# Reordering hand-written engine streams where attention and feed-forward meet

## The chip, the cores and the metric

The kernel runs on one core of one Trainium2 chip. The metric is the device time of one execution in microseconds (us). Three executions of the kernel before took 1476.2, 1476.34 and 1478.03 us, median 1476.34. The engines are PE (TensorE), DVE (VectorE), ACT (ScalarE), POOL (GpSimd) and SP (SyncE, which issues most DMAs).

## The reference

The program is a small network on 8 sequences of 256 tokens with 128 channels. Parts of it are: a two-layer local transformer that is run twice with the same weights (called site 0 and site 1 below), a dense attention with distance decay between them, then experts, a linear attention and experts again. The change touches the two sites, and one vector of the dense attention that is prepared in site 0. One layer of a site is:

```
h = shift_token(x); q, k, v = split(h @ wqkv)            # 8 heads of 64
q, k = rotary_xpos(l2norm(q) * qs, l2norm(k) * ksc)
o = local_attention(q, k, v)                             # window 64, looks one window back
x = x + o @ wo
h = layernorm(shift_token(x)) * lg + lb
a, g = split(h @ w1 + b1)
x = x + (a * gelu(g)) @ w2 + b2
```

and of the dense attention `alpha = softplus(decay_alpha)`, computed as max(a,0) + ln(1 + exp(-|a|)).

## The kernel before

All activations stay on the chip. A layer has an attention part over 16 tiles of 128 tokens (tile q) and a feed-forward part over 8 blocks of 256 tokens (block b, tiles 2b and 2b+1). Every engine has its own instruction stream, written out by hand: each function below waits on counting semaphores, issues its instructions and increments one. Nothing reorders the streams: an engine that waits holds up all that is written behind it.

The attention pipeline of layer l is `lo0` or `lo1`; `lo.step(q)` on an engine issues what that engine does in step q, for several tiles at once. The functions that the text speaks of:

- PE: `q_proj` (L612), `k_proj` (L606), `q_turn` (L628) and `k_turn` (L636, both transposes), `sims` (L646 and L658, logits), `turn` (L670, transpose of the probabilities), `pv` (L691), `out_proj` (L703), `v_proj` (L620). `out_proj(15)`, of the last tile, waits for `o_ready` of tile 15 (from ACT) and for `x1_done` of tile 14 (from DVE).
- ACT: `exps` (L850), `v_out` (L861), `pt_out` (L831, the copy of turned probabilities), `o_out` (L824, copy of the attention output, gives `o_ready`), `square` (L817), `qk_out` (L839).
- DVE: `rope` (L741, L743), `squares` (L763, L768), `maxima` (L775), `norm` (L752, L755), `result` of the attention (L786, gives `x1_done`).
- POOL: `k_sum` (L906), `q_sum` (L913), `power` (L918 and three small ones), `k_scaled` (L898), in this order for each tile; `k_turn` waits for `k_scaled`.

The feed-forward pipeline is `ff0` or `ff1`. `ff(j)` on PE issues `up(j)` (L974, 12 products), `turned(j+1)` (L960), `down(j-1)` (L986) and `x_turned` (L1000). On ACT it issues `gelu(j)` (three pieces, L1110), `h_out(j+1)` (L1115) and `x_out` (L518 to L521). On DVE it issues `normed(j+1)` (L1049), `act(j)` (three pieces, L1059) with `stats(j+2)` (L1031, L1036) between them, the feed-forward's `result(j-1)` (L1066), and in layer 1 the statistics and the normalisation of the next stage (L1072, L1080).

The site functions interleave both pipelines where they meet: four times from attention to feed-forward (`lo0` to `ff0` and `lo1` to `ff1`, in both sites), twice from `ff0` to `lo1`. Exp, Gelu and Ln live in different function tables of ACT, and a switch is an ACT_TABLE_LOAD of its own.

Of the kernel before, what the change touches and what calls it, by code (L numbers as in the profile page):

```python
# [11 lines left out]
ALU = mybir.AluOpType  # L12
ACT = mybir.ActivationFunctionType
# [4 lines left out]
NBATCH, SEQ = 8, 256  # L18
# [103 lines left out]
def build(nc, a, out):  # L122
    with ExitStack() as ctx:
# [3 lines left out]
        s = Semaphores(*[ctx.enter_context(nc.semaphore(n)) for n in SEMS])  # L127
# [26 lines left out]
        alpha = sb("alpha", [P, AH])  # L154
        alpha_w = sb("alpha_w", [P, 3, AH])
# [180 lines left out]
        N_FIRST, N_VEC, N_ROWS, N_LATE = 7, 21, 6, 31  # L336
# [829 lines left out]
        def site_pe(pe, site, ph):  # L1166
            lo0, ff0 = lo_pe(pe, 0, 2 * site), ff_pe(pe, 0, 2 * site)
            lo1, ff1 = lo_pe(pe, 1, 2 * site + 1), ff_pe(pe, 1, 2 * site + 1)
            for q in range(-2, NT):
                lo0.step(q)  # L1170
            ff0(-1)
            lo0.step(NT)
            ff0(0)
            lo0.step(NT + 1)
            for j in range(1, 5):
                ff0(j)
            lo1.k_proj(0)
            lo1.q_proj(0)
            ff0(5)
            ff0(6)  # L1180
            lo1.k_proj(1)
            ff0(7)
            lo1.q_turn(0)
            lo1.q_proj(1)
            ff0(8)
            lo1.k_turn(0)
            ff0(9)
            for q in range(NT):
                lo1.step(q)
# [8 lines left out]
        ALPHA_AT = 6  # L1198

        def site_dve(dve, site, ph):  # L1200
            coef = COEF[1 + 2 * site]
            lo0, ff0 = lo_dve(dve, 0, 2 * site), ff_dve(dve, 0, 2 * site, coef)
            lo1, ff1 = lo_dve(dve, 1, 2 * site + 1), ff_dve(dve, 1, 2 * site + 1, coef)
            for q in range(-2, NT - 1):
                lo0.step(q)
                if q == ALPHA_AT and not site:
                    dve.wait_ge(s.ld_late, 16 * N_LATE)
                    dve.scalar_tensor_tensor(alpha_w[:, 0, :], alpha[:, :], -1.0, alpha[:, :], ALU.mult, ALU.min)\
                        .then_inc(s.alpha_ready, 1)
            ff0(-2)  # L1210
            lo0.step(NT - 1)
            ff0(-1)
            lo0.step(NT)
            lo0.step(NT + 1)
            ff0(0)
            lo0.step(NT + 2)
            for j in range(1, 6):
                ff0(j)
            lo1.rope(0, 1)
            ff0(6)  # L1220
            lo1.rope(0, 0)
            lo1.squares(0)
            ff0(7)
            lo1.rope(1, 1)
            ff0(8)
            for q in range(NT - 1):
                lo1.step(q)
            ff1(-2)
            lo1.step(NT - 1)
            ff1(-1)  # L1230
            lo1.step(NT)
            lo1.step(NT + 1)
            ff1(0)
            lo1.step(NT + 2)
            for j in range(1, NBATCH + 2):
                ff1(j)
            if not site:
                dve.wait_ge(s.alpha_ready, 3)
                dve.scalar_tensor_tensor(alpha[:, :], alpha[:, :], 0.0, alpha_w[:, 2, :], ALU.max, ALU.add)\
                    .then_inc(s.alpha_ready, 1)  # L1240
            phase_end(dve, "dve", ph)

        def site_act(act, site, ph):
# [2 lines left out]
            act.preload_act_table(ACT.Exp)  # L1246
            for q in range(-3, NT):
                lo0.step(q)
                if q == ALPHA_AT + 3 and not site:
                    act.wait_ge(s.alpha_ready, 1)  # L1250
                    act.activation(alpha_w[:, 1, :], alpha_w[:, 0, :], ACT.Exp).then_inc(s.alpha_ready, 1)
            lo0.step(NT)
            ff0(-1)
            act.preload_act_table(ACT.Gelu)
            lo0.step(NT + 1)
            for j in range(5):
                ff0(j)
            lo1.square(0, 1)
            ff0(5)
            lo1.square(0, 0)  # L1260
            ff0(6)
            ff0(7)
            act.preload_act_table(ACT.Exp)
# [12 lines left out]
            lo1.step(NT + 1)  # L1276
            for j in range(NBATCH):
                ff1(j)
            if not site:
                act.wait_ge(s.alpha_ready, 2)  # L1280
                act.activation(alpha_w[:, 2, :], alpha_w[:, 1, :], ACT.Ln, bias=1.0).then_inc(s.alpha_ready, 1)
            for j in range(NBATCH, NBATCH + 3):
                ff1(j)
            phase_end(act, "act", ph)

# [1082 lines left out]
```

## Time and profile before

| | before |
|---|---|
| time, median of 3 runs | 1476.34 us |
| time of the profiled execution | 1476.34 us |
| span of the profiled execution | 1474.6 us |
| mean granted TensorE clock | 0.926 |
| PE busy | 1211.4 us (82%) |
| DVE busy | 986.2 us (67%) |
| ACT busy | 840.4 us (57%) |
| POOL busy | 821.9 us (56%) |
| site 0, site 1 | about 30 to 402 us, about 611 to 986 us of the span |

The span runs from the first instruction to the last; the time is 1.74 us longer. A row of the timeline gives the start, the duration, the engine, the line of the kernel, what is written from what, how many instructions are merged in it, and in brackets how long the engine had been idle before it and who released it. Instructions of one engine overlap at their ends, so that a start can lie some tenths before the end of the row above.

### The profile page before, as it was taken

Reading aid. Unit: us, or ns where it says so; the run is one execution under the profiler, and the core shown is the slowest. Engines: PE = TensorE matmul, PEld = TensorE weight load, DVE = VectorE, ACT = ScalarE, POOL = GpSimd, SP = SyncE. Lnnn points to the kernel's source line nnn. Section 1 sums busy time; section 2 is a strip of 40 time slices with the busy share of each in tenths; the row PEclk is TensorE's granted clock in tenths of the full one; section 3 lists DMA queues with packets and bytes.
Section 4 is the critical chain, followed back from the end, with each engine's and each line's share of the span. In section 5 each row is a group of like instructions: output and inputs, shape, how many; then the busy total and the mean of one; then the engine's idle time right before and its main releaser. Section 6 shows DMA issues by size and latency. Waiting matters only on the chain. (4 is left out here: it accounts for less than half of the span.)

```text
span 1474.6 us, 36549 instructions
## 1 busy us (share of the span) xinstructions
PE 1211.4 (82%) x12613; PEld 894.4 (61%) x12614; DVE 986.2 (67%) x2544; ACT 840.4 (57%) x2458; POOL 821.9 (56%) x860
## 2 busy tenths in 40 slices
PE   3899898998889889499989999897978255679773
PEld 1567685766655555256667666675967234549773
DVE  4899668996856555589966899686422556574224
ACT  2799858997435445389976899643333221234332
POOL 2899548995544430488945899442666300126662
PEclk8999999999989999799999999997999767589997
DMA  6001100111000000001110011133555300025554
GB/s 196 17 20 30 27 17 8 29 25 26 15 2 3 3 3 3 1 14 24 24 26 14 16 23 23 32 92 93 171 163 168 93 0 1 29 80 170 160 171 136
DMA packets 69840, 79.21 MB, mean 54 GB/s; under 512 B 26599, under 2 KB 49830, under 8 KB 69542
## 3 DMA queue, kind: packets, MB, share of 16 engines
q1 hardware_dynamic: 64037, 65.49, 16.0%
q0 software_dynamic: 5632, 11.55, 2.6%
q8 instruction: 96, 1.57, 0.4%
q14 instruction: 75, 0.61, 0.1%
HBM read 55.52 MB, written 8.91 MB: 44 GB/s over the span
## 5 line engine op out<-in xcount | busy, mean ns | idle before, releaser
L918 POOL TENSOR_TENSOR rnp<-ss,mhalf 128x16 f32<-128x16 f32 x64 | 186.3, 2911 | 22.7 <-DVE ss L768 21.8
L1995 DVE SCALAR_TENSOR_TENSOR act_b<-bank,vec,gl 128x128 f32<-128x128 f32 x264 | 76.6, 345 | 180.4 <-PE bank L1742 60.2
L1818 ACT ACTIVATE gl<-bank,vec 128x128 f32<-128x128 f32 x264 | 77.7, 365 | 137.4 <-PE bank L1742 114.3
L2037 POOL DMA_INDIRECT arena<-u_rows,inv_u x88 | 86.5, 983 | 116.9 <-DVE inv_u L1966 42.4
L1742 PE MATMUL bank<-arena 128*128 128x128 f32 x1056 | 140.8, 285 | 2.7 <-DMA arena<-in_L_ffn_We 1.2
L1742 PEld LDWEIGHTS bank<-arena 128*128 128x128 f32 x1056 | 130.7, 199 | 11.0 <-issue 3.9
L850 ACT ACTIVATE pA<-bank,nb,rn 128x128 f32<-128x128 f32 x256 | 113.2, 466 | 12.5 <-DVE nb L779 12.4
L850 ACT ACTIVATE pB<-bank,nb,rn 128x128 f32<-128x128 f32 x256 | 113.2, 464 | 10.9 <-DVE nb L779 10.9
L1542 DVE TENSOR_REDUCE act_b<-bank 128x2 f32<-128x512 f32 x128 | 79.5, 685 | 45.8 <-PE bank L1431 45.8
L913 POOL TENSOR_TENSOR arena<-arena 128x512 f32<-128x512 f32 x64 | 104.2, 1628 | 10.4 <-DVE arena L743 10.4
L2043 POOL DMA_INDIRECT y_rows<-stg,inv_u x88 | 87.1, 990 | 35.4 <-issue 23.8
L741 DVE TENSOR_TENSOR arena<-bank,arena 128x512 f32<-128x512 f32 x128 | 87.2, 681 | 23.4 <-ACT arena L817 23.1
L906 POOL TENSOR_TENSOR arena<-arena 128x512 f32<-128x512 f32 x64 | 82.2, 1285 | 18.2 <-DVE arena L743 9.3
L974 PE MATMUL bank<-hT,arena 128*128 128x256 f32 (+1 forms) x384 | 89.2, 382 | 0.0
L817 ACT ACTIVATE arena<-bank 128x512 f32<-128x512 f32 x128 | 76.8, 603 | 21.5 <-DVE ss L763 8.3
L775 DVE TENSOR_REDUCE mx<-bank 128x4 f32<-128x512 f32 x128 | 81.7, 677 | 11.0 <-PE bank L658 10.8
L551 POOL TENSOR_SCALAR rs<-mv 128x8 f32<-128x8 f32 x8 | 2.8, 348 | 153.2 <-DVE mv L479 153.1
L831 ACT ACTIVATE pT<-bank 128x512 f32<-128x512 f32 x128 | 77.9, 609 | 18.0 <-PE bank L670 17.5
L839 ACT ACTIVATE arena<-bank 128x512 f32<-128x512 f32 x128 | 79.3, 620 | 15.1 <-PE bank L636 9.7
L743 DVE TENSOR_TENSOR arena<-bank,arena 128x512 f32<-128x512 f32 x128 | 86.8, 678 | 0.0
L691 PE MATMUL bank<-pT,arena 128*64 128x64 f32 (+1 forms) x1536 | 71.9, 243 | 7.7 <-DMA arena<-arena 6.5
L1756 PE MATMUL bank<-arena,act_b 128*128 x528 | 75.6, 279 | 2.8 <-issue 2.8
(326 smaller groups left out, 3254.9 us busy)
## 6 DMA issues: line engine op xcount, KB each, us to landing
arena<-in_L_ffn_We SPq DMA_DIRECT2D x88, 384.0 KB
arena<-arena SPq DMA_DIRECT2D x64, 128.0 KB, 2.3
arena<-in_L_ffn_We SPq DMA_DIRECT2D x3, 768.0 KB, 7.2
arena<-U SPq DMA_DIRECT2D x32, 64.0 KB
u_rows<-U SPq DMA_DIRECT2D x2, 1024.0 KB, 5.2
U<-y_rows SPq DMA_DIRECT2D x4, 512.0 KB, 5.3
uT<-y_rows SPq DMA_DIRECT2D x4, 512.0 KB, 6.2
arena<-U SPq DMA_DIRECT2D x32, 63.5 KB
```

The lines of the kernel that those rows point to most:

```text
L741: dve.tensor_tensor(heads(rab[:, 2 * k, :]), heads(bank[:, :]), bc(rtab[:, l, 2 * k, q % 2, :].unsqueeze(1), [P, LH, LD]), ALU.mult)
L743: dve.tensor_tensor(rab[:, 2 * k + 1, :].rearrange("p (h a d) -> p h a d", h=LH, a=2), flipped(bank[:, :]), bc(rtab[:, l, 2 * k + 1, q % 2 ...
L775: dve.tensor_reduce(mx8[:, par, x, :], BS[x][:, :].rearrange("p (u k) -> p u k", u=4), AX_X, ALU.max)\
L850: m = act.activation(pr[:, u * P:(u + 1) * P], BS[x][:, u * P:(u + 1) * P], ACT.Exp, bias=nb8[:, par, x, u:u + 1], scale=rn[:, q % 4, 1, 2 ...
L906: pool.tensor_tensor(kadd[:, :], rab[:, 2, :], rab[:, 3, :], ALU.add).then_inc(s.kadd_ready, 1)
L913: pool.tensor_tensor(qr[:, :], rab[:, 0, :], rab[:, 1, :], ALU.add).then_inc(s.qr_ready, 1)
L918: pool.tensor_tensor(rnp[:, :], ss[:, 1, :], mhalf[:, :], ALU.pow).then_inc(s.rn_self, 1)
L974: m = pe.matmul(MG[c][0:n, g * SEQ:(g + 1) * SEQ], w1[:, g * HID + h0:g * HID + h0 + n], hT2[:, :], start=True, stop=True)
L1542: dve.tensor_reduce(mpad[:, r, :, m_row(g, r)], AS[g][:, :].rearrange("p (t k) -> p t k", t=2), AX_X, ALU.max).then_inc(s.a_mx, 1)
L1742: m = pe.matmul(bank[q % 2][:, j * P:(j + 1) * P], we1[q][:, half * HR + j * P:half * HR + (j + 1) * P], xT[:, q, :], start=True, stop=True)
L2037: pool.indirect_dma_start(xg[:, n % XG, :], None, u_rows[:, :], bass.IndirectOffsetOnAxis(ap=inv_u[:, 0, n:n + 1], axis=0))\
L2043: pool.indirect_dma_start(y_rows[:, :], bass.IndirectOffsetOnAxis(ap=inv_u[:, 1, n:n + 1], axis=0), yb[:, n % 4, :], None)\
```

## The change

No instruction is added to or taken from the computation; their order in the streams of PE, DVE and ACT changes. Three things move.

1. From attention to feed-forward (four places). ACT's table load for Gelu and `h_out(0)` now stand ahead of `lo.step(16)`, and `gelu(0)` and `h_out(1)` ahead of `lo.step(17)`, which holds `o_out(15)`. On DVE the whole of `ff(0)` stands ahead of `lo.step(17)`, which holds `result(14)`. PE's stream is as it was there.
2. From `ff0` to `lo1` (two places). The first projections, ropes, squares and transposes of layer 1 stand one feed-forward block later on PE, DVE and (for some) ACT.
3. `alpha` (site 0 only). The first step on DVE and the Exp on ACT leave the middle of `lo0`, and the Ln leaves the tail of `ff1`. Exp and Ln now stand together on ACT between `lo0.step(15)` and the table load for Gelu; DVE's last step stands behind `ff0(3)`.

```diff
@@ site_pe
-            for j in range(1, 5):
+            for j in range(1, 6):
                 ff0(j)
             lo1.k_proj(0)
             lo1.q_proj(0)
-            ff0(5)
             ff0(6)
+            ff0(7)
             lo1.k_proj(1)
-            ff0(7)
+            ff0(8)
+            lo1.q_proj(1)
             lo1.q_turn(0)
-            lo1.q_proj(1)
-            ff0(8)
+            ff0(9)
             lo1.k_turn(0)
-            ff0(9)
@@ site_dve
-                if q == ALPHA_AT and not site:
-                    dve.wait_ge(s.ld_late, 16 * N_LATE)
-                    dve.scalar_tensor_tensor(alpha_w[:, 0, :], ...).then_inc(s.alpha_ready, 1)
             ff0(-2)
             lo0.step(NT - 1)
             ff0(-1)
+            if not site:
+                dve.wait_ge(s.ld_late, 16 * N_LATE)
+                dve.scalar_tensor_tensor(alpha_w[:, 0, :], ...).then_inc(s.alpha_ready, 1)
             lo0.step(NT)
+            ff0(0)
             lo0.step(NT + 1)
-            ff0(0)
             lo0.step(NT + 2)
-            for j in range(1, 6):
+            for j in range(1, 4):
+                ff0(j)
+            if not site:
+                dve.wait_ge(s.alpha_ready, 3)
+                dve.scalar_tensor_tensor(alpha[:, :], ...).then_inc(s.alpha_ready, 1)
+            for j in range(4, 7):
                 ff0(j)
             lo1.rope(0, 1)
-            ff0(6)
+            ff0(7)
             lo1.rope(0, 0)
             lo1.squares(0)
-            ff0(7)
+            ff0(8)
             lo1.rope(1, 1)
-            ff0(8)
...
             lo1.step(NT)
+            ff1(0)
             lo1.step(NT + 1)
-            ff1(0)
@@ site_act
+            if not site:
+                act.wait_ge(s.alpha_ready, 1)
+                act.activation(alpha_w[:, 1, :], alpha_w[:, 0, :], ACT.Exp).then_inc(s.alpha_ready, 1)
+                act.wait_ge(s.alpha_ready, 2)
+                act.activation(alpha_w[:, 2, :], alpha_w[:, 1, :], ACT.Ln, bias=1.0).then_inc(s.alpha_ready, 1)
+            act.preload_act_table(ACT.Gelu)
+            ff0(-1)
             lo0.step(NT)
-            ff0(-1)
-            act.preload_act_table(ACT.Gelu)
+            ff0(0)
             lo0.step(NT + 1)
-            for j in range(5):
+            for j in range(1, 6):
                 ff0(j)
             lo1.square(0, 1)
-            ff0(5)
+            ff0(6)
             lo1.square(0, 0)
-            ff0(6)
             ff0(7)
             act.preload_act_table(ACT.Exp)
             lo1.square(1, 1)
-            lo1.qk_out(0, 0)
             ff0(8)
             lo1.square(1, 0)
+            lo1.qk_out(0, 0)
             ff0(9)
...
+            act.preload_act_table(ACT.Gelu)
+            ff1(-1)
             lo1.step(NT)
-            ff1(-1)
-            act.preload_act_table(ACT.Gelu)
+            ff1(0)
             lo1.step(NT + 1)
```

ACT's stream in site 0 from `v_out(15)` on. First before: `pt_out(15,0)`, `o_out(14)`, `pt_out(15,1)`, `h_out(0)`, the load for Gelu, `o_out(15)`, and then the three pieces of `gelu(0)` and `h_out(1)`.

```order
L861 ACTIVATE arena<-bank 128x512
L831 ACTIVATE pT<-bank 128x512
L824 ACTIVATE oT<-bank 128x512
L831 ACTIVATE pT<-bank 128x512
L1115 ACTIVATE hT<-bank,vec 128x256
L1254 ACT_TABLE_LOAD
L824 ACTIVATE oT<-bank 128x512
L1110 ACTIVATE gl<-bank,vec 128x256 x2
L1110 ACTIVATE gl<-bank,vec 85x256
L1115 ACTIVATE hT<-bank,vec 128x256
```

The same stretch of ACT's stream with the change; the last row here, L824, is `o_out(15)`.

```order
L861 ACTIVATE arena<-bank 128x512
L831 ACTIVATE pT<-bank 128x512
L1249 ACTIVATE alpha_w<-alpha_w 128x16
L1251 ACT_TABLE_LOAD
L1251 ACTIVATE alpha_w<-alpha_w 128x16
L1252 ACT_TABLE_LOAD
L1115 ACTIVATE hT<-bank,vec 128x256
L824 ACTIVATE oT<-bank 128x512
L831 ACTIVATE pT<-bank 128x512
L1110 ACTIVATE gl<-bank,vec 128x256 x2
L1110 ACTIVATE gl<-bank,vec 85x256
L1115 ACTIVATE hT<-bank,vec 128x256
L824 ACTIVATE oT<-bank 128x512
```

`o_out(14)` has moved behind the table loads and `h_out(0)`, and `o_out(15)` behind `gelu(0)` and `h_out(1)`. In site 1 the rows of L1249 and L1251 are absent.

DVE's stream from `ff0` to `lo1` before, from the feed-forward's `result(4)` on. L741 and L743 are a rope, L763 and L768 are `squares(0)`.

```order
L1066 TENSOR_TENSOR U<-bank,U 128x256
L741 TENSOR_TENSOR arena<-bank,arena 128x512
L743 TENSOR_TENSOR arena<-bank,arena 128x512
L1049 TENSOR_SCALAR hn<-arena,mv,rs 128x128 x2
L1059 SCALAR_TENSOR_TENSOR act_b<-bank,vec,gl 128x256 x2
L1059 SCALAR_TENSOR_TENSOR act_b<-bank,vec,gl 85x256
L1066 TENSOR_TENSOR U<-bank,U 128x256
L741 TENSOR_TENSOR arena<-bank,arena 128x512
L743 TENSOR_TENSOR arena<-bank,arena 128x512
L763 TENSOR_REDUCE ss<-arena 128x16
L768 TENSOR_SCALAR ss<-ss 128x16
```

The same stretch with the change, from `result(4)` to `squares(0)`.

```order
L1066 TENSOR_TENSOR U<-bank,U 128x256
L1049 TENSOR_SCALAR hn<-arena,mv,rs 128x128 x2
L1059 SCALAR_TENSOR_TENSOR act_b<-bank,vec,gl 128x256 x2
L1059 SCALAR_TENSOR_TENSOR act_b<-bank,vec,gl 85x256
L1066 TENSOR_TENSOR U<-bank,U 128x256
L741 TENSOR_TENSOR arena<-bank,arena 128x512
L743 TENSOR_TENSOR arena<-bank,arena 128x512
L1059 SCALAR_TENSOR_TENSOR act_b<-bank,vec,gl 128x256 x2
L1059 SCALAR_TENSOR_TENSOR act_b<-bank,vec,gl 85x256
L1066 TENSOR_TENSOR U<-bank,U 128x256
L741 TENSOR_TENSOR arena<-bank,arena 128x512
```

`rope(0,1)` stands behind `result(5)` instead of `result(4)`, and `rope(0,0)` with `squares(0)` behind `result(6)` instead of `result(5)`.

## Rows read from the trace of the kernel before

**Rows 1.** Busy time by stretch, start of `lo1` in site 0: span, engines, clock

```profile
230.00:232.00 2.00, 2.00 (x5) 1.04 (x4) 1.97 (x3) 2.00 (x8) 2.00 (x2) 0.50 0.00 0
232.00:234.00 2.00, 2.00 (x9) 1.11 (x7) 1.97 (x5) 0.73 (x3) 1.88 (x2) 0.82 0.00 0
234.00:338.00 104.00, 102.80 (x1116) 72.35 (x1114) 96.87 (x188) 95.75 (x299) 92.66 (x89) 1.00 0.10 22
```

**Rows 2.** Timeline of PE, from `lo0` to `ff0` in site 0

```profile
176.73 1.09 PE L703 MATMUL bank<-arena,oT 128*128 128x128 f32 x8
178.72 1.15 PE L691 MATMUL bank<-pT,arena 128*64 128x64 f32 x32 [0.91 <-DMA arena<-arena]
179.80 2.86 PE L974 MATMUL bank<-hT,arena 128*128 128x256 f32 x12
...
182.72 1.06 PE L703 MATMUL bank<-arena,oT 128*128 128x128 f32 x8
183.67 2.86 PE L974 MATMUL bank<-hT,arena 128*128 128x256 f32 x12
```

**Rows 3.** Timeline of ACT, the same place

```profile
175.49 0.63 ACT L831 ACTIVATE pT<-bank 128x512 f32<-128x512 f32 x1
175.96 0.64 ACT L824 ACTIVATE oT<-bank 128x512 f32<-128x512 f32 x1
...
177.42 0.56 ACT L1115 ACTIVATE hT<-bank,vec 128x256 f32<-128x256 f32 x1
178.00 1.28 ACT L1254 ACT_TABLE_LOAD   x1
...
182.70 0.47 ACT L1110 ACTIVATE gl<-bank,vec 85x256 f32<-85x256 f32 x1 [0.39 <-PE bank L974]
183.07 0.55 ACT L1115 ACTIVATE hT<-bank,vec 128x256 f32<-128x256 f32 x1
```

**Rows 4.** Timeline of DVE, the same place

```profile
183.20 0.48 DVE L1059 SCALAR_TENSOR_TENSOR act_b<-bank,vec,gl 85x256 f32<-85x256 f32 x1 [0.20 <-ACT gl L1110]
```

**Rows 5.** Timeline of PE, from `lo1` to `ff1` in site 1

```profile
942.77 2.86 PE L974 MATMUL bank<-hT,arena 128*128 128x256 f32 x12
...
946.64 2.86 PE L974 MATMUL bank<-hT,arena 128*128 128x256 f32 x12
```

**Rows 6.** All instructions of line L1281, `alpha`'s Ln: ns min/median/max, starts

```profile
L1281 ACT ACTIVATE alpha_w<-alpha_w x1: 217/217/217, 398.1 to 398.1; 128x16 f32<-128x16 f32 x1
```

**Rows 7.** Timeline of DVE, in `ff1` of site 0

```profile
367.99 0.42 DVE L1066 TENSOR_TENSOR U<-bank,U 128x256 f32<-128x256 f32 x1 [0.57 <-PE bank L986]
```

**Rows 8.** Timeline of PE, from `ff0` to `lo1` in site 0

```profile
210.25 0.44 PE L960 MATMUL bank<-ident_sb,hn 128*128 128x128 f32 x2 [0.36 <-DVE hn L1049]
...
212.94 2.75 PE L974 MATMUL bank<-hT,arena 128*128 128x256 f32 x12
...
229.45 1.12 PE L636 MATMUL bank<-ident_sb,arena 128*128 128x128 f32 x4 [2.28 <-POOL arena L898]
...
238.62 0.60 PE L636 MATMUL bank<-ident_sb,arena 128*128 128x128 f32 x4
```

**Rows 9.** Timeline of DVE, from `ff0` to `lo1` in site 0

```profile
212.40 0.68 DVE L741 TENSOR_TENSOR arena<-bank,arena 128x512 f32<-128x512 f32 x1
...
217.07 0.42 DVE L1066 TENSOR_TENSOR U<-bank,U 128x256 f32<-128x256 f32 x1 [0.35 <-PE bank L986]
```

**Rows 10.** Timeline of POOL, from `ff0` to `lo1` in site 0

```profile
215.14 2.91 POOL L918 TENSOR_TENSOR rnp<-ss,mhalf 128x16 f32<-128x16 f32 x1
...
221.37 1.27 POOL L906 TENSOR_TENSOR arena<-arena 128x512 f32<-128x512 f32 x1 [1.33 <-DVE arena L743]
...
223.12 1.27 POOL L913 TENSOR_TENSOR arena<-arena 128x512 f32<-128x512 f32 x1 [0.48 <-DVE arena L743]
...
236.54 1.04 POOL L898 TENSOR_TENSOR arena<-arena,rn 128x512 f32<-128x512 f32 x1
```

**Rows 11.** What PE waited for ahead of L960 (`turned`), whole run: us, times

```profile
  DVE hn L1049: 11.2, 19
```

More of the change, by code:

```diff
@@ L1196, in site_pe @@
             phase_end(pe, "pe", ph)
-        ALPHA_AT = 6
         def site_dve(dve, site, ph):
@@ L1205, in site_dve @@
                 lo0.step(q)
-                if q == ALPHA_AT and not site:
-                    dve.wait_ge(s.ld_late, 16 * N_LATE)
-                    dve.scalar_tensor_tensor(alpha_w[:, 0, :], alpha[:, :], -1.0, alpha[:, :], ALU.mult, ALU.min)\
-                        .then_inc(s.alpha_ready, 1)
             ff0(-2)
@@ L1212, in site_dve @@
             ff0(-1)
+            if not site:
+                dve.wait_ge(s.ld_late, 16 * N_LATE)
+                dve.scalar_tensor_tensor(alpha_w[:, 0, :], alpha[:, :], -1.0, alpha[:, :], ALU.mult, ALU.min)\
+                    .then_inc(s.alpha_ready, 1)
             lo0.step(NT)
+            ff0(0)
             lo0.step(NT + 1)
-            ff0(0)
             lo0.step(NT + 2)
-            for j in range(1, 6):
+            for j in range(1, 4):
+                ff0(j)
+            if not site:
+                dve.wait_ge(s.alpha_ready, 3)
+                dve.scalar_tensor_tensor(alpha[:, :], alpha[:, :], 0.0, alpha_w[:, 2, :], ALU.max, ALU.add)\
+                    .then_inc(s.alpha_ready, 1)
+            for j in range(4, 7):
                 ff0(j)
             lo1.rope(0, 1)
-            ff0(6)
+            ff0(7)
             lo1.rope(0, 0)
             lo1.squares(0)
-            ff0(7)
+            ff0(8)
             lo1.rope(1, 1)
-            ff0(8)
             for q in range(NT - 1):
@@ L1236, in site_dve @@
                 ff1(j)
[L1237 to L1240, printed above, removed]
             phase_end(dve, "dve", ph)
@@ L1248, in site_act @@
                 lo0.step(q)
-                if q == ALPHA_AT + 3 and not site:
-                    act.wait_ge(s.alpha_ready, 1)
-                    act.activation(alpha_w[:, 1, :], alpha_w[:, 0, :], ACT.Exp).then_inc(s.alpha_ready, 1)
+            if not site:
[5 more added lines that the diff above has]
+            ff0(-1)
             lo0.step(NT)
-            ff0(-1)
-            act.preload_act_table(ACT.Gelu)
+            ff0(0)
             lo0.step(NT + 1)
-            for j in range(5):
+            for j in range(1, 6):
                 ff0(j)
             lo1.square(0, 1)
-            ff0(5)
+            ff0(6)
             lo1.square(0, 0)
-            ff0(6)
             ff0(7)
@@ L1272, in site_act @@
                 lo1.step(q)
+            act.preload_act_table(ACT.Gelu)
+            ff1(-1)
             lo1.step(NT)
-            ff1(-1)
-            act.preload_act_table(ACT.Gelu)
+            ff1(0)
             lo1.step(NT + 1)
[L1277 to L1282, printed above, removed]
+            for j in range(1, NBATCH + 3):
                 ff1(j)
```

## The prediction, made before the changed kernel ran

> **What bounds the kernel now.** I read the busy times by stretch first, to see which engine is full in a site. In the middle of layer 1's attention PE is busy 102.80 of 104.00 us at full clock, with DVE, ACT and POOL at 89 to 93% [rows 1]. So in a site PE is the bound, and a delay of PE that nothing later gives back lengthens the run. Then I read the timelines of PE and ACT where attention hands over to feed-forward, since PE does idle there. PE waits 0.91 us for the DMA that brings the neighbour's v ahead of `pv(15)` [rows 2], and from `up(0)` at 179.80 on it has no gap: `out_proj(15)` starts 2.92 us after it and `up(1)` 3.87 us after it [rows 2]. The last of the four places has the same 3.87 us [rows 5], so one place stands for four. Last I read the timelines where `ff0` hands over to `lo1`: PE waits 2.28 us for POOL's `k_scaled(1)` [rows 8], and POOL had waited 1.33 and 0.48 us for ropes of DVE [rows 10].
>
> **Attention to feed-forward, four places.** PE's stream is unchanged there, so I ask only when its releasers come. I lay the new ACT order on the times of rows 3.
>
> First, `o_out(14)`. Now it starts at 175.96, directly behind `pt_out(15,0)`. With the change the table load (1.28 us) starts when that ends, 175.49 + 0.63 = 176.12, and ends at 177.4; `h_out(0)` follows, with 0.56 us, and lets its successor start some 0.4 us after its own start, as 183.07 against 182.70 shows for the same size [rows 3]. `o_out(14)` then starts at 177.8 instead of 175.96, and `out_proj(14)` on PE at 178.6 instead of 176.73, 1.8 to 1.9 us late. Between it and `pv(15)` lie 178.72 - 176.73 = 1.99 us, of which some 1.0 is its own work, so 1.0 us is slack under the DMA wait. What is left, 0.8 us, moves `up(0)`.
>
> Second, `out_proj(15)`, which waits for `o_out(15)`. That stood ahead of `gelu(0)` and now stands behind `h_out(1)`. Counted from the start of `up(0)`: the last piece of `gelu(0)` starts 182.70 - 179.80 = 2.90 later, `h_out(1)` 0.37 after that, `o_out(15)` 0.4 after that and takes 0.6 [rows 3], and PE needs 0.1 more. That is 4.4 instead of 2.92, a loss of 1.5 us. DVE does no better: `result(14)`, for which `out_proj(15)` waits too, now stands behind the last piece of `act(0)`, which ends 3.9 after `up(0)` [rows 4]; with its own 0.3 that makes 4.2. So putting one of the two back would not help.
>
> Nothing queued behind can absorb this. In `ff0` PE is dense behind `up(1)`. In `ff1` DVE becomes the bound, but its dense run begins with the feed-forward's `result(0)`, which waits for PE [rows 7], and so starts late by the same amount. One place: 0.8 + 1.5 = 2.3 us; three places without `alpha`: 6.9 us. What the order could give, `normed(1)` and `gelu(0)` ahead of the leftovers, I cost at nothing: both wait for PE's `up(0)` or serve a PE that is busy.
>
> **Alpha, site 0.** Ahead of the load for Gelu now stand an Exp, a load for Ln and the Ln: 0.22 + 1.28 + 0.22 us, the Exp taken like the Ln of the same size [rows 3, 6], less 0.1 for the overlap with `pt_out(15,0)`, so 1.6 us. The DMA slack of this place is already used up, so all of it reaches `up(0)`: 2.3 + 1.6 = 3.9 us. In the tail of `ff1` the Ln and its load vanish at 398.1 [rows 6], but ACT waited for PE there and had slack; I take 0, and the most it can give is 1.5. Bounds for the 1.6: 0 if DMA is late by as much, 1.7 without any overlap.
>
> The Trainium skill, page "ScalarE: Activation LUTs", section "What ACT_TABLE_LOAD costs", speaks against the change more strongly: a switch of sets costs the load of about 1.28 us and also a drain of about 1.38 us. In the trace `h_out(0)` ends at 177.98 and the load starts at 178.00 [rows 3], so the drain is no extra time here. By the page's sum the five loads that enter the path (four for Gelu, one for Ln) would add some 6.9 us to my total.
>
> **Feed-forward to attention, two places.** PE's work is the same. The projections of tile 0 stand one block later, so `up(7)` comes earlier: `k_proj(1)` (0.9) is no longer ahead of it, and the wait for `hn` of 0.36 and its restart go [rows 8]; together 1.4 us. `rope(0,0)` stood behind `result(5)` and started at 212.40; now it stands behind `result(6)`, which moves from 217.07 to 215.7, so it starts at 216.0 [rows 9], 3.6 us late. `squares(0)` and `power(0)` follow it, the latter at 218.7 instead of 215.14. POOL then has no wait: of the 3.6 us its idle 1.33 + 0.48 = 1.8 us is used up [rows 10], and 1.8 us is left for `k_scaled(1)` and so for `k_turn(1)`. By `k_turn(2)` POOL is ahead of PE by 238.62 - (236.54 + 1.04) = 1.0 us [rows 8, 10], so at least 0.8 us stays. PE also waits longer ahead of `k_turn(0)`, some 3.5 us. I take 1.2 us a place, between 0.8 and 1.8; 2.4 us for both. Bounds from both sides: -0.4, if POOL's lateness is all hidden and only the wait for `hn` goes, and 3.4, if the long idle of PE brings its clock down over `sims(0)` too.
>
> On that clock: right after the wait of 2.28 us PE runs at the lower level, 1.2 GHz, for all of 230 to 232 and 0.36 of the next 2 us (0.82 granted) [rows 1]. At least 2.7 us at half speed cost 1.4 us. This is in the time already; the change may move it.
>
> **Sum.** 6.9 + 3.9 + 2.4 = 13.2 us. The profiled execution took 1476.34 us (span 1474.6 and 1.74 around it), which is also the median. Forecast: 1476.3 + 13.2 = 1489.5 us.
>
> **Rivals.**
>
> *Part of it is absorbed (10%).* If start-up slack of `lo1`, where PE waits 2.28 us, takes what `ff0` brings late, the two `lo0` places count little. Left are the two `lo1` places, 4.6 us, and 2 of the rest: 1482 to 1483 us. Against it: POOL, for which PE waits there, itself waits for DVE and PE's feed-forward, so it is late by the same.
>
> *More waits, lower clock (14%).* Site 0's `out_proj(14)` would wait some 3.2 us, longer than the 2.28 us after which the clock fell. If each of the six places loses another 1.4 us so, the time is 1489.5 + 8.4 = 1498 us. For it: rows 1. Against it: the waits of the three other attention places are some 1.7 us, and the lower clock partly covers idle time. The page's drain would come to nearly the same, 1496 us, and is seen nowhere, so it adds nothing to this chance.
>
> *The head start on DVE wins, faster (6%).* `ff(0)` now stands ahead of `result(14)`, so `normed(1)` runs up to 1.8 us sooner. PE waited for `hn` 19 times, 11.2 us in all [rows 11]. If DVE kept that head start through each feed-forward part, these waits would go, and if `o_out(15)` proved not to be waited for, the time would be 1476.3 - 11.2 = 1465 us. It decides whether `up(1)` starts less than 3.87 us after `up(0)`. Against it: `result(0)` of the feed-forward waits for PE [rows 7], which resets any head start.
>
> *The change doesn't bite (5%).* The releasers are late but PE is held by something else as long: no change, 1476 us. The wait of 0.91 us for the DMA is too short for that.
>
> **How the numbers follow.** The forecast holds 65%, with a range of its own of 1485 to 1495 us. The whole range, 1482 to 1497 us, takes in the absorbed case and most of the clock case. A difference under 0.2% (3 us) can't be told from none. Faster: 0.06. Within 0.2%: 0.06, the last rival and a rest of the first. Slower: 0.88.
>
> **What would show it.** Behind the change `up(1)` starts 5.3 to 5.4 us after `up(0)` in all four places, with PE idle some 1.3 us ahead of `out_proj(15)`, released by ACT's L824. The wait for the DMA at `pv(15)` is gone and one of 1.7 us stands ahead of `out_proj(14)`, some 3.2 us in site 0's `lo0`. `power(0)` of `lo1` starts right behind its predecessor with `k_sum(1)` following without idle. Site 0 is longer by some 7.4 us and site 1 by 5.8; all other stages are as long as before. If `up(0)` to `up(1)` stays 3.87 us, the prediction is wrong.

## The result, and the profile after

The kernel with the change took 1504.04 us (median of 5 runs, 1499.88 to 1505.84), that is 1.018 times the time before, 95% interval [1.0164, 1.0197]. The loss is 27.7 us. The prediction said 13.2 us and a range up to 1497 us: the direction was right, the size is less than half of the loss, and the time lies outside the range.

| | before | after |
|---|---|---|
| time, median | 1476.34 us | 1504.04 us |
| profiled execution: time, span | 1476.34, 1474.6 us | 1500.89, 1499.1 us |
| mean granted TensorE clock | 0.926 | 0.917 |
| PE busy | 1211.4 us | 1229.8 us |
| DVE, ACT, POOL busy | 986.2, 840.4, 821.9 us | 986.2, 842.4, 822.1 us |

The page of after has the first hint. It gives busy time, share and number of instructions:

```profile
PE 1229.8 (82%) x12613; PEld 909.5 (61%) x12614; DVE 986.2 (66%) x2544; ACT 842.4 (56%) x2458; POOL 822.1 (55%) x860
```

PE's instructions are the same and it was busy 18 us longer: not only does it wait more, its work takes longer. The timeline of PE in after, from `lo0` to `ff0` in site 0, answers to [rows 2]:

```profile
176.15 0.63 PE L670 MATMUL bank<-ident_sb,pB 128*128 128x128 f32 x4 [1.23 <-ACT pT L831]
180.06 2.08 PE L703 MATMUL bank<-arena,oT 128*128 128x128 f32 x8 [3.28 <-ACT oT L824]
182.06 1.98 PE L691 MATMUL bank<-pT,arena 128*64 128x64 f32 x32
183.97 3.44 PE L974 MATMUL bank<-hT,arena 128*128 128x256 f32 x12
...
188.91 1.16 PE L703 MATMUL bank<-arena,oT 128*128 128x128 f32 x8 [1.28 <-ACT oT L824]
189.90 2.76 PE L974 MATMUL bank<-hT,arena 128*128 128x256 f32 x12
```

Both predicted waits stand there: 3.28 us (forecast 3.2) ahead of `out_proj(14)` and 1.28 us (forecast 1.3) ahead of `out_proj(15)`, and the wait for the DMA is gone. What was not in the sum is the second column. `out_proj(14)` takes 2.08 us instead of 1.09, `pv(15)` 1.98 instead of 1.15 and `up(0)` 3.44 instead of 2.86 [rows 2]. The sign that the prediction named, `up(1)` 5.3 to 5.4 us behind `up(0)`, stands at the second and third of the four places (5.35 us each); at the first and the fourth it is 5.93 and 6.05 us.

Busy time by stretch, with engines, granted clock, DMA share and GB/s as in [rows 1], says why:

```profile
178.00:184.00 6.00, 3.94 (x41) 3.61 (x41) 0.00 (x0) 2.48 (x4) 0.00 (x0) 0.53 0.10 22
364.00:370.00 6.00, 4.25 (x45) 3.75 (x45) 0.44 (x2) 2.80 (x4) 0.00 (x0) 0.72 0.30 67
226.00:236.00 10.00, 6.55 (x49) 3.94 (x50) 5.74 (x9) 3.48 (x8) 9.29 (x11) 0.83 0.01 2
774.00:784.00 10.00, 7.26 (x58) 6.19 (x59) 2.17 (x8) 4.24 (x9) 1.63 (x3) 0.83 0.20 45
957.00:967.00 10.00, 7.12 (x56) 5.41 (x57) 2.25 (x6) 5.80 (x16) 0.71 (x1) 0.83 0.18 39
```

The clock column is the one before the last two. The rows are both handovers of site 0, the start of `lo1` there, and both handovers of site 1; the start of `lo1` in site 1 has the same wait of 3.45 us and a longer stretch at the low clock (`sims(0)` too takes 1.84 us there, instead of 1.03 in site 0). At each of the six places PE fell to its lower level of 1.2 GHz for a part of the stretch (0.53 in the first is nearly the whole of it). Of these six, before the change, it fell at the two starts of `lo1` alone. The same rows of PE at another handover show how little waiting it took; here from `lo1` to `ff1` in site 0:

```profile
366.38 2.08 PE L703 MATMUL bank<-arena,oT 128*128 128x128 f32 x8 [1.65 <-ACT oT L824]
368.39 1.64 PE L691 MATMUL bank<-pT,arena 128*64 128x64 f32 x32
369.96 2.86 PE L974 MATMUL bank<-hT,arena 128*128 128x256 f32 x12
...
374.31 1.16 PE L703 MATMUL bank<-arena,oT 128*128 128x128 f32 x8 [1.28 <-ACT oT L824]
```

Behind a wait of 1.65 us PE ran its next 3.1 us at the half clock (granted 0.50 from 366.1 to 369.5): `out_proj(14)` and most of `pv(15)`. Behind the later wait of 1.28 us nothing did.

ACT's timeline of after, site 0, answers to [rows 3] and shows the order that was forecast: Exp (not shown), load, Ln, load, `h_out(0)`, and only then `o_out(14)`.

```profile
175.38 0.63 ACT L831 ACTIVATE pT<-bank 128x512 f32<-128x512 f32 x1
...
176.13 1.28 ACT L1251 ACT_TABLE_LOAD   x1
177.42 0.22 ACT L1251 ACTIVATE alpha_w<-alpha_w 128x16 f32<-128x16 f32 x1
177.66 1.28 ACT L1252 ACT_TABLE_LOAD   x1
178.95 0.56 ACT L1115 ACTIVATE hT<-bank,vec 128x256 f32<-128x256 f32 x1
179.42 0.59 ACT L824 ACTIVATE oT<-bank 128x512 f32<-128x512 f32 x1
```

Last, PE's timeline at the start of `lo1` in site 0 answers to [rows 8]:

```profile
229.79 1.11 PE L636 MATMUL bank<-ident_sb,arena 128*128 128x128 f32 x4 [3.45 <-POOL arena L898]
230.70 1.91 PE L606 MATMUL bank<-arena,uT 128*128 128x512 f32 x2
232.41 1.31 PE L612 MATMUL bank<-arena,uT 128*128 128x512 f32 x2
...
237.28 0.66 PE L636 MATMUL bank<-ident_sb,arena 128*128 128x128 f32 x4 [0.62 <-POOL arena L898]
```

The wait of 3.45 us (forecast 3.5) stands ahead of `k_turn(0)`, and of the 2.28 us ahead of `k_turn(1)` 0.62 are left. The half clock has moved with the long wait, from behind `k_turn(1)` to behind `k_turn(0)`. POOL's rows show what was predicted of it: `power(0)`, `k_scaled(0)`, and then `k_sum(1)` without the idle time of 1.33 us [rows 10].

```profile
224.84 2.91 POOL L918 TENSOR_TENSOR rnp<-ss,mhalf 128x16 f32<-128x16 f32 x1
...
228.69 1.04 POOL L898 TENSOR_TENSOR arena<-arena,rn 128x512 f32<-128x512 f32 x1
229.88 1.27 POOL L906 TENSOR_TENSOR arena<-arena 128x512 f32<-128x512 f32 x1
```

To see where the time went I took the same instruction of PE in both traces and noted how much later it starts. The table holds what each place adds to that lateness, and its last row takes in how late or early the trace was ahead of the first place (-0.5 to +1.4 us). Entries are rounded one by one. The columns on the right are experiments told below: the changed kernel with PE kept busy in its waits, and each part of the change alone.

| us added at | predicted | after | after, waits filled | order at the handovers alone | `lo1` start alone |
|---|---|---|---|---|---|
| `lo0` to `ff0`, site 0 | 3.9 | 6.2 | 3.9 | 3.8 | -0.1 |
| `ff0` to `lo1`, site 0 | 1.2 | 1.9 | 0.5 | 0.0 | 3.3 |
| `lo1` to `ff1`, site 0 | 2.3 | 3.7 | 2.3 | 3.8 | -0.1 |
| between the sites | 0 | 2.1 | 0.3 | -0.1 | 0.7 |
| `lo0` to `ff0`, site 1 | 2.3 | 3.9 | 2.3 | 3.8 | 0.0 |
| `ff0` to `lo1`, site 1 | 1.2 | 3.3 | 0.5 | 0.0 | 3.3 |
| `lo1` to `ff1`, site 1 | 2.3 | 3.8 | 2.3 | 3.8 | -0.1 |
| sum with the start, at the end of site 1 | 13.2 | 24.7 | 11.9 | 14.5 | 8.5 |

The row between the sites needs care. In the traces of all the kernels told below it runs from -1.7 to +2.7 us. Two kernels in which PE keeps its full clock at all six places (only `o_out(15)` and `result(14)` late, and `result(14)` alone) have +2.2 and +2.7 us there. So the 2.1 us of after can't be put on the places that changed.

### The profile page after: what moved, and what is told of

Read it like the earlier page. It is cut to its first block and busy times, and to the rows that moved or that the text cites. A ratio compares the mean times of both kernels' runs of the same rounds, so it can differ in the third digit from the quotient of the medians.

```text
span 1499.1 us, 36549 instructions
## 1 busy us (share of the span) xinstructions
PE 1229.8 (82%) x12613; PEld 909.5 (61%) x12614; DVE 986.2 (66%) x2544; ACT 842.4 (56%) x2458; POOL 822.1 (55%) x860
## 5 line engine op out<-in xcount | busy, mean ns | idle before, releaser
L1738 PE MATMUL bank<-arena 128*128 128x128 f32 x1056 | 147.7, 294 | 4.4 <-issue 2.1
L1738 PEld LDWEIGHTS bank<-arena 128*128 128x128 f32 x1056 | 137.3, 207 | 12.6 <-issue 7.3
L850 ACT ACTIVATE pA<-bank,nb,rn 128x128 f32<-128x128 f32 x256 | 113.3, 464 | 12.8 <-DVE nb L779 12.4
L2039 POOL DMA_INDIRECT y_rows<-stg,inv_u x88 | 87.2, 990 | 36.7 <-issue 22.6
L741 DVE TENSOR_TENSOR arena<-bank,arena 128x512 f32<-128x512 f32 x128 | 87.1, 680 | 23.9 <-ACT arena L817 23.8
L743 DVE TENSOR_TENSOR arena<-bank,arena 128x512 f32<-128x512 f32 x128 | 86.6, 677 | 0.0
L831 ACT ACTIVATE pT<-bank 128x512 f32<-128x512 f32 x128 | 77.7, 607 | 13.9 <-PE bank L670 13.5
L703 PE MATMUL bank<-arena,oT 128*128 128x128 f32 x512 | 73.4, 288 | 13.3 <-ACT oT L824 13.3
L1110 ACT ACTIVATE gl<-bank,vec 128x256 f32<-128x256 f32 (+1 forms) x96 | 45.4, 473 | 67.6 <-PE bank L974 67.0
```

The lines of the kernel that those rows point to most:

```text
L741: dve.tensor_tensor(heads(rab[:, 2 * k, :]), heads(bank[:, :]), bc(rtab[:, l, 2 * k, q % 2, :].unsqueeze(1), [P, LH, LD]), ALU.mult)
L743: dve.tensor_tensor(rab[:, 2 * k + 1, :].rearrange("p (h a d) -> p h a d", h=LH, a=2), flipped(bank[:, :]), bc(rtab[:, l, 2 * k + 1, q % 2 ...
L850: m = act.activation(pr[:, u * P:(u + 1) * P], BS[x][:, u * P:(u + 1) * P], ACT.Exp, bias=nb8[:, par, x, u:u + 1], scale=rn[:, q % 4, 1, 2 ...
L1738: m = pe.matmul(bank[q % 2][:, j * P:(j + 1) * P], we1[q][:, half * HR + j * P:half * HR + (j + 1) * P], xT[:, q, :], start=True, stop=True)
L2039: pool.indirect_dma_start(y_rows[:, :], bass.IndirectOffsetOnAxis(ap=inv_u[:, 1, n:n + 1], axis=0), yb[:, n % 4, :], None)\
```

## The experiments

My theory after reading the two traces: the waits are those that I forecast and the rest is PE's clock. The rival: the rest is waiting or contention that the forecast overlooked, and the low clock only lies beside it.

The kernel before ran again beside each group of experiments, with medians from 1476.41 to 1478.56 us. Each ratio, and each loss given with a plus sign, is against that run of it.

**Keeping PE busy in its waits.** This leaves the changed order as it is and gives PE products that nothing reads, of a constant with a weight, ahead of the instructions that wait.

```diff
+            def fill(n, bank):
+                for _ in range(n):
+                    pe.matmul(B[bank][:, :], ident[:, :], wqkv_l(l, 0), start=True, stop=True)
...
+                if q >= NT:
+                    fill(FILL[pb] if q == NT else 1, 1)
...
+                if l and q == 0:
+                    fill(1, 6)
```

`FILL` is (3, 1, 1, 1): three products stand ahead of `out_proj(14)` in site 0's `lo0`, and one at each other wait of `out_proj`. One stands ahead of `k_turn(1)` of `lo1`, and three more ahead of its `k_turn(0)`.

> The kernel after the change, with idle PE filled by products that nobody reads (fp32, 128x512, 0.86 us each at full clock, into a free PSUM bank): 3 ahead of out_proj(14) in site 0's lo0 and 1 in the other three places, 1 ahead of out_proj(15) in all four, 3 ahead of k_turn(0) and 1 ahead of k_turn(1) of lo1 in both sites. They fit into the waits, so no releaser comes later. Theory 'clock': the waits are the size I predicted (13 to 14 us in all) and the rest of the loss is PE at 1.2 GHz behind them. Then the clock stays up and the time is 1488 to 1493 us. Rival 'waits': the rest comes from waits that I didn't count, and filling changes nothing: 1499 to 1505 us.

Measured: 1490.65 us, ratio 1.0087 [1.007, 1.0104]. PE in site 0, from `lo0` to `ff0` (lines are two to ten higher, L710 is the unread product):

```profile
176.52 2.74 PE L710 MATMUL bank<-arena,ident_sb 128*128 128x512 f32 x6
179.96 1.16 PE L705 MATMUL bank<-arena,oT 128*128 128x128 f32 x8 [0.70 <-ACT oT L834]
181.05 1.15 PE L693 MATMUL bank<-pT,arena 128*64 128x64 f32 x32
182.13 2.86 PE L984 MATMUL bank<-hT,arena 128*128 128x256 f32 x12
...
186.49 1.16 PE L705 MATMUL bank<-arena,oT 128*128 128x128 f32 x8 [0.42 <-ACT oT L834]
```

`out_proj(14)` starts at 179.96, within 0.1 us of after's 180.06, since ACT releases it as late as ever. But it now takes 1.16 instead of 2.08 us, and `up(1)` follows at 187.48 instead of 189.90. So the low clock took some 13 us of the 27.7 (1504.04 - 1490.65), and with the waits filled the change costs 12.5 us. A part of the 13 us, some 1.2 us at each start of `lo1`, is a low clock that the kernel before had too. At the four handovers the table's column has the forecast's terms to 0.1 us. `up(1)` stands 5.35 us behind `up(0)` in all four, as forecast. The rival theory falls.

**The parts of the change alone.** Each is put into the kernel before: the order at the four handovers on ACT and DVE (without `alpha`), the start of `lo1` on PE, DVE and ACT in both sites, and the move of `alpha`. The first, on ACT (DVE likewise has `ff(0)` ahead of `lo.step(NT + 1)`):

```diff
-            lo0.step(NT)
-            ff0(-1)
             act.preload_act_table(ACT.Gelu)
+            ff0(-1)
+            lo0.step(NT)
+            ff0(0)
             lo0.step(NT + 1)
```

> The kernel before with move 1 alone (the new order at the four places from attention to feed-forward on ACT and DVE, without alpha and without the later start of lo1). Theory 'clock': 2.3 us of waits a place and 1.3 to 1.6 us of half clock, 3.7 to 3.9 us a place, so 1476.3 + 15 = 1491 to 1493 us. Rival 'waits': 2.3 us a place, 1485 to 1486 us.

Measured: 1493.55 us, ratio 1.0112 [1.009, 1.0134], so +15.4 us. The four places add 3.8 to 3.9 us each in the trace, where the waits alone would add 2.3 (site 0's `lo0` has no `alpha` here), and the start of `lo1` adds nothing.

The second, on PE:

```diff
-            for j in range(1, 5):
+            for j in range(1, 6):
                 ff0(j)
             lo1.k_proj(0)
             lo1.q_proj(0)
-            ff0(5)
             ff0(6)
+            ff0(7)
...
```

> The kernel before with move 2 alone (projections, ropes and squares of lo1 one feed-forward block later). My forecast was 1.2 us a place, 1478.7 us. The trace of after shows 1.9 and 3.3 us in the two places, so by theory 'clock' 1481 to 1482 us; if the 3.3 of site 1 hangs on move 1 ahead of it, 1480 us.

Measured: 1483.9 us, ratio 1.0045 [1.0031, 1.006], so +5.8 us. Each start of `lo1` adds 3.3 us. PE there:

```profile
225.04 1.12 PE L636 MATMUL bank<-ident_sb,arena 128*128 128x128 f32 x4 [3.46 <-POOL arena L898]
225.94 1.92 PE L606 MATMUL bank<-arena,uT 128*128 128x512 f32 x2
227.65 1.91 PE L612 MATMUL bank<-arena,uT 128*128 128x512 f32 x2
228.58 1.84 PE L646 MATMUL bank<-band_r,ident_r 128*128 128x512 f32 x2
```

Now `sims(0)` too runs at the lower level: L646 takes 1.84 us. This is the upper bound that the prediction named (3.4 us) and did not take.

The third, on ACT, ahead of `lo0.step(NT)`:

```diff
+            if not site:
+                act.wait_ge(s.alpha_ready, 1)
+                act.activation(alpha_w[:, 1, :], alpha_w[:, 0, :], ACT.Exp).then_inc(s.alpha_ready, 1)
+                act.wait_ge(s.alpha_ready, 2)
+                act.activation(alpha_w[:, 2, :], alpha_w[:, 1, :], ACT.Ln, bias=1.0).then_inc(s.alpha_ready, 1)
```

> The kernel before with Exp, table load and Ln of alpha moved between lo0.step(15) and what follows on ACT in site 0, and its first step on DVE beside it; nothing else (DVE's last step stays at the end of ff1). Here the table load for Gelu still stands behind pt_out(15,1), so o_out(14) comes 1.7 us later, of which 1.0 us is slack of the DMA wait: 0.7 to 0.8 us by waits alone, 1477.1 us; with a stretch of half clock behind it up to 2 us, 1478.3 us.

Measured: 1479.51 us, ratio 1.0011 [1.0001, 1.002], so +1.4 us, although its place is 2.2 us longer in the trace. `out_proj(14)` waits 1.40 us there and then takes 2.05 us:

```profile
179.28 2.05 PE L703 MATMUL bank<-arena,oT 128*128 128x128 f32 x8 [1.40 <-ACT oT L824]
181.27 1.81 PE L691 MATMUL bank<-pT,arena 128*64 128x64 f32 x32
```

The three parts sum to 22.6 us, of some 26 for the whole against the same before (1478.12). What is missing fits `alpha`: alone it can use the slack under the DMA, and in the whole change the load for Gelu has used that already. No run tests this, and the sum compares runs of different groups.

**Inside the handover.** Of the first part, one kernel does only the load and `h_out(0)` ahead of `o_out(14)`, on ACT at all four places:

```diff
-            lo0.step(NT)
-            ff0(-1)
             act.preload_act_table(ACT.Gelu)
+            ff0(-1)
+            lo0.step(NT)
```

> The kernel before with one piece of move 1: on ACT the table load for Gelu and h_out(0) ahead of lo.step(16) at the four places; o_out(15) and DVE's result(14) stay early. By waits 0.8 us a place, 1480 to 1481 us (+3.2). By theory 'clock' PE's idle 1.65 us ahead of out_proj(14) brings half clock over out_proj(14) and pv(15), as in the full move, another 1.4 us a place: +8 to +9 us, 1486 us.

Measured: 1483.74 us, ratio 1.0063 [1.0041, 1.0084]. The places add 3.6, 0.9, 2.4 and 1.0 us, where the wait term is 0.8. PE in site 0:

```profile
178.82 2.08 PE L703 MATMUL bank<-arena,oT 128*128 128x128 f32 x8 [1.65 <-ACT oT L824]
180.82 1.98 PE L691 MATMUL bank<-pT,arena 128*64 128x64 f32 x32
182.73 3.83 PE L974 MATMUL bank<-hT,arena 128*128 128x256 f32 x12
```

The same wait brings the lower clock in two of four places and not in the others; in site 0's `lo0` it lasts into `up(0)`, which takes 3.83 us instead of 2.86. From the trace I can't say what decides between the places.

The next puts only `o_out(15)` and `result(14)` late, with ACT's load in its old place:

```diff
             act.preload_act_table(ACT.Gelu)
+            ff0(0)
             lo0.step(NT + 1)
-            for j in range(5):
+            for j in range(1, 5):
                 ff0(j)
```

> The kernel before with the other piece of move 1: on ACT gelu(0) and h_out(1) ahead of lo.step(17), which holds o_out(15), and on DVE ff(0) ahead of lo.step(17), which holds result(14); the table load stays where it was. By waits 1.5 us a place, +6.0 us, 1483 to 1484 us. The idle PE ahead of out_proj(15) is 1.3 us, less than that at out_proj(14); if it alone brings half clock over up(1), up to +13 us.

Measured: 1482.87 us, ratio 1.0048 [1.0032, 1.0063].

```profile
178.69 1.15 PE L691 MATMUL bank<-pT,arena 128*64 128x64 f32 x32 [0.90 <-DMA arena<-arena]
...
184.12 1.16 PE L703 MATMUL bank<-arena,oT 128*128 128x128 f32 x8 [1.28 <-ACT oT L824]
185.12 2.76 PE L974 MATMUL bank<-hT,arena 128*128 128x256 f32 x12
```

`up(1)` follows `up(0)` after 5.35 us instead of 3.87 at each place, which is the forecast's second term of 1.5 us. The lateness grows by 1.3 to 1.4 us a place, the clock stays full, and the wait for the DMA is where it was.

And the last leaves ACT alone and moves DVE's `result(14)` only:

```diff
             lo0.step(NT)
-            lo0.step(NT + 1)
             ff0(0)
+            lo0.step(NT + 1)
```

> The kernel before with ff(0) ahead of lo.step(17) on DVE alone, at the four places; ACT as before. The prediction said that putting ACT's part back would not help, because result(14) ends 4.2 us after up(0) against 2.92 us at which out_proj(15) starts now: +1.3 us a place, +5.2 us, 1482 to 1483 us. If out_proj(15) doesn't hang on result(14): no change, 1477 to 1478 us.

Measured: 1482.3 us, ratio 1.0032 [1.0018, 1.0047].

```profile
184.87 1.13 PE L703 MATMUL bank<-arena,oT 128*128 128x128 f32 x8 [1.14 <-DVE U L786]
```

With ACT left alone, DVE's `result(14)` alone is late by nearly as much: 1.14 us of wait, released by L786, and `up(1)` 1.3 us later behind `up(0)`. That is the prediction's remark that putting one of the two back would not help. In these three kernels five of six starts of `lo1` are 1.2 us shorter than in the trace of before, though nothing was changed there.

**The same filling in other kernels.** If a low clock costs so much, the kernel before should gain where its own clock falls: at the start of `lo0`, where PE waits 4.37 us for POOL at 41.66, and at the start of `lo1` [rows 1].

```diff
+                if l and q == 0:
+                    fill(2, 6)
+                if not l and q == -1:
+                    fill(4, 6)
```

(`q == -1` of `lo0` stands ahead of `k_turn(0)`, `q == 0` of `lo1` ahead of `k_turn(1)`.)

> The kernel before with PE's idle stretches at the start of each attention pipeline filled by products that nobody reads: 4 of 0.86 us ahead of k_turn(0) of lo0 and 2 ahead of k_turn(1) of lo1, in both sites. Theory 'clock': the stretch of half clock behind each of these waits goes; in lo1 that is 3.4 us at half clock, 0 to 1.7 us a place, in lo0 as much again, so 1 to 5 us faster, 1472 to 1476 us. Rival: POOL, not PE, is the bound behind these waits, and nothing changes.

Measured: 1473.04 us, ratio 0.9979 [0.9968, 0.999]. That is 0.2% faster than the kernel before, with an interval clear of 1. At the start of `lo0` the filled wait keeps the clock up:

```profile
36.88 3.60 PE L710 MATMUL bank<-arena,ident_sb 128*128 128x512 f32 x8
41.41 0.66 PE L638 MATMUL bank<-ident_sb,arena 128*128 128x128 f32 x4 [0.93 <-POOL arena L910]
...
48.91 0.66 PE L638 MATMUL bank<-ident_sb,arena 128*128 128x128 f32 x4 [2.18 <-POOL arena L910]
```

The next wait for POOL grows to 2.18 us and takes back a part: POOL, not PE, was what held this place. By the end of site 1 the trace is 6.1 us ahead, and by the end of the span 1.8.

> The kernel before with the filling of e8 at lo1 alone: 2 products of 0.86 us ahead of k_turn(1) of lo1 in both sites, inside PE's wait of 2.28 us. In e8's trace lo1 gained 1.2 us in each site. By that 2.4 us faster, 1474 us; if lo0's fillers gave all that the median of e8 showed, no change.

Measured: 1478.64 us, ratio 1.0002 [0.9993, 1.0011]. The gain of 2.4 us did not come. The other outcome named, no change because the fillers of `lo0` gave all that the median showed, is the one that fits. In the trace each start of `lo1` is 1.1 to 1.2 us shorter, as it should be, but the total does not show it. A likely reason, argued and not tested: of the 18 starts of `lo1` in the traces of nine kernels that leave this place alone, before among them, 8 are 1.2 us shorter too. PE's wait there is 2.28 to 2.30 us in all 18. So behind the same wait the clock falls in some traces and not in others, and filling the wait would gain less on average than the one trace of before promised. It also follows that a single trace can be off by 1.2 us at each such place.

The last of the kind is the kernel with the early load alone, and one unread product ahead of `out_proj(14)`:

```diff
+        FILL = (1, 1, 1, 1)
...
+                if q >= NT:
+                    fill(FILL[pb] if q == NT else 0, 1)
```

> The kernel of e5 (table load and h_out(0) early on ACT) with one product that nobody reads (0.86 us) ahead of out_proj(14) at the four places, inside PE's wait of 1.65 us. The releasers are those of e5. Theory 'clock': the half clock behind the wait goes and the 0.8 us a place of my prediction is left, 1479 to 1480 us, 3 to 4 us less than e5. Rival: the load itself costs more than 0.8 us by waits, and the time stays at e5's 1483.7.

Measured: 1486.81 us, ratio 1.0049 [1.0034, 1.0064]. The time missed, the mechanism did not. The four places add 0.9 to 1.0 us each instead of up to 3.6, at full clock:

```profile
176.40 1.02 PE L710 MATMUL bank<-arena,ident_sb 128*128 128x512 f32 x2
178.21 1.16 PE L705 MATMUL bank<-arena,oT 128*128 128x128 f32 x8 [0.79 <-ACT oT L834]
179.30 1.15 PE L693 MATMUL bank<-pT,arena 128*64 128x64 f32 x32
180.38 2.86 PE L984 MATMUL bank<-hT,arena 128*128 128x256 f32 x12
```

At the end of site 1 this run is 3.7 us behind the kernel before and at the end of the span 10.7: 5.8 us of that have come by 1180 us, in the stage that follows, with the same instructions. So the question was whether the stages behind the sites take a time that depends on when they begin.

**A plain delay.** The kernel before, with unread products in the middle of the last attention, where PE is dense and at full clock.

```diff
+                if pb == 3 and q == 5:
+                    fill(4, 6)
```

The second has eight of them.

> The kernel before with four unread products on PE ahead of k_turn(6) of site 1's lo1, in the middle of the last attention, where PE is dense at full clock. They do nothing but make every later stage start later by a known amount, 4 x 0.42 = 1.7 us. Theory A (the stages behind the sites take the same time whenever they start): time +1.7 us, 1478.1, and the shift in the trace stays 1.7 to the end of the span. Theory B (the time of the stages behind depends on where in time they fall, which would explain 3.7 us of shift at the end of site 1 becoming 10.7 us of span in the run with the early load and one filler): the total differs from +1.7 by several us, and the granted clock of the stretch from 985 us on differs from before's.

> The same with eight products, 8 x 0.42 = 3.4 us, close to the 3.7 us that the run with the early load and one filler had at the end of site 1. Theory A: time +3.4 us, 1479.8. Theory B: it comes near that run's +8, or anything else than +3.4 by more than 2 us.

Measured: 1483.64 us, ratio 1.0035 [1.0022, 1.0048], and 1487.04 us, ratio 1.0052 [1.0039, 1.0065], that is +5.1 and +8.5 us. My numbers for the delay were wrong: a product of this size is two records in the trace, and takes 0.86 us and not 0.42. PE's timeline of the two:

```profile
857.92 3.60 PE L710 MATMUL bank<-arena,ident_sb 128*128 128x512 f32 x8
```

```profile
856.26 7.03 PE L710 MATMUL bank<-arena,ident_sb 128*128 128x512 f32 x16
```

So the delays were 3.4 and 6.9 us. Against these the times are 1.7 and 1.6 us too long, inside the intervals (some 1.9 us to either side). Of each delay the trace has 3.0 and 6.3 us left at the end of site 1, and against these the rest is some 2 us. By theory A, with the right delay, both fit within the noise or at its edge; theory B is not needed for them, and not excluded for a rest of 2 us. The single traces vary more: between the end of site 1 and the end of the span they gained or lost -1.9 us (only `o_out(15)` and `result(14)` late) to +7.0 us (early load with one product) against before, and the plain delays +1.5 and +4.4. They vary ahead of the edit too: at 170 us the trace of the shorter delay is 3.0 us behind that of before, though nothing in it has changed by then. The granted clock behind the sites, which theory B named as its sign, is 0.84 in before, 0.83 in both delays and 0.81 in the run with the early load and one product, and PE is busy there for 336.0, 338.1, 344.4 and 346.8 us. So the clock has a part in it, but not all: the run that gained 1.9 us was busy for 339.7 us, longer than before. What makes them vary is not settled. The median of the early load with filling is above that without, 1486.81 us against 1483.74, but the kernel before was slower in that group too (1478.47 against 1476.41). By the ratios, 1.0049 and 1.0063 with intervals that overlap, the times show neither a gain nor a loss from the filling.

## Why the prediction was wrong, step by step

1. **What bounds a site.** Held: nothing later in a site gave back what a handover lost, in any of the traces, except where the clock at the start of `lo1` changed.
2. **0.8 us for `o_out(14)` behind the load.** Held. The run with the early load and a filled wait adds 0.9 to 1.0 us at each place. PE's wait was 1.65 us, forecast some 1.7.
3. **1.5 us for `o_out(15)` and `result(14)`.** Held: `up(1)` comes 1.5 us later behind `up(0)` in the run with both, 1.3 with DVE's alone.
4. **1.6 us for `alpha`.** Held in the changed kernel with filled waits: 3.9 us at the place, as forecast. The loss at this place in the kernel as changed is 6.2.
5. **1.2 us at the start of `lo1`.** Mis-sized: 1.9 and 3.3 us in the whole change, and 3.3 in either site where this part stands alone. POOL's part was right: its idle time was used up, and `power(1)` starts 1.7 us later than what stands ahead of it (forecast 1.8 for `k_scaled(1)`). With filled waits a start costs 0.5 us. As filling takes 1.2 out of the kernel before too, the lateness by itself is again 1.7, inside the 0.8 to 1.8 that I gave. What was not in the 1.2 is that the half clock behind the wait of 3.45 us lasts as long as the one it replaces in site 0, and longer in site 1 and in both sites where this part stands alone. There the upper bound of 3.4 us, which the prediction named, was nearly reached.
6. **The clock, set at nothing.** This is the step that failed. The prediction read from [rows 1] that a wait of 2.28 us had brought the half clock and cost 1.4 us, wrote "this is in the time already; the change may move it", and put it in no term of the sum. The rival "More waits, lower clock" had the mechanism and nearly its price (1.4 us a place; measured 1.4 to 1.6 at three handovers and 2.3 in site 0's `lo0`), but 14% of the chance, on the argument that waits of 1.7 us are shorter than 2.28. That took one wait that did bring the lower clock for the shortest one that can. The length of one wait does not decide it: the 2.28 us themselves brought the fall in 10 of 18 cases, a wait of 2.18 us at 48.91 in the kernel before with filling brought none, and 1.65 us brought it in all seven cases with the order of the handovers changed and in two of four with the early load alone. The prediction also looked at each wait by itself: right ahead of `out_proj(14)` stand only 0.6 us of work and then another wait, of 1.23 us for L831, which the traces with the changed and the unchanged order have alike. That this neighbour has a part in the fall is argued; no run takes it away.
7. **"All other stages are as long as before".** Missed by 2.1 us between the sites in this trace. With filled waits 0.3 is left, but as told under the table other traces have up to 2.7 us there without a fall at the changed places, so the cause stays open. The rest of the difference, 24.7 us at the end of site 1 and 27.7 in the medians, is mostly that the profiled execution of after was 3.2 us shorter than its median.

The trace with filled waits has 11.9 us at the end of site 1, and that of after 12.8 us more. From the table the second number is 2.3 + 1.4 + 1.6 + 1.5 at the handovers, 1.4 + 2.8 at the starts of `lo1` and 1.8 between the sites. The first six, 11.0 us, are the low clock at the changed places, where the prediction had nothing; the 1.8 us can't be put on it. Even the rival would have come out short, at 1498 us.

The Trainium skill, page "TensorE: Matmul & The Clock Gate", section "Why this matters for your kernels", tells authors to avoid long idle gaps of PE between bursts of matmuls, since such a gap brings the clock down. The trace agrees for the waits of 3.28 and 3.45 us. But here the clock fell behind waits of 1.65 us too, shorter than the gaps that the page warns of, and there the measurement decides. Used on the waits that I had forecast, the rule would have priced site 0's first handover and the starts of `lo1`, and missed the other three.

The other rivals. "Absorbed": no trace has it. "The head start on DVE wins": it did not, and I had also priced it wrongly. The 11.2 us of [rows 11] add up waits of PE and of its weight loads. The view of line L960 on PE alone has, for before:

```profile
  DVE hn L1049: 3.4, 8
```

and for after:

```profile
  DVE hn L1049: 2.7, 6
```

So 3.4 us was the most to be won, and 0.7 was won. "The change doesn't bite": every releaser named came later. The Trainium skill, page "ScalarE: Activation LUTs", section "What ACT_TABLE_LOAD costs", puts a drain beside each table load. The trace disagrees again, with `alpha`'s Ln ending at 177.64 and the next load starting at 177.66.

## What to carry to other kernels

When a change adds a wait to TensorE, price it twice: the wait itself, and the work behind it at half the clock. Look at the idle time just ahead of it too: the waits of 1.65 us that brought the fall here stood just behind another one. Whether a given short wait brings it can differ between executions, so give the price as a range. Where the wait can't be removed, unread products in it cost nothing as long as they end before the release (here they gave back some 13 of 27.7 us). But a gain read from one trace need not show in the median: 2.4 us won so at two places of the kernel before did not. And where a view sums waits by who is waited for, check which engine waits before taking the sum as a bound.

## What the runs showed of the hardware that was not expected

- Waits of 1.40 (`alpha` alone) and 1.65 us, with 0.6 us of work between them and one of 1.23 us, were followed by some 3 to 6 us of PE's work at 1.2 GHz. Behind waits of 1.28 and 1.14 us the durations stayed those of the full clock.
- The same wait of 1.65 us in the same code brought it in two of four places (early load alone) and in all four when the rest of the order at the handovers had changed as well. The same wait of 2.28 to 2.30 us at the start of `lo1` brought it in 10 of 18.
- The price of one such fall in the changed kernel ran from 1.4 to 2.3 us at the handovers.
- A product of 128x128 by 128x512 in this type is two records in the trace, 0.86 us for both at full clock.
- The stages behind the sites differ by up to 9 us between traces of kernels that are alike there.
